# Reordering the start and the end of a graph-attention layer: a spread by a matrix product, copies of two pairs first, mixes first in the tail

### Which function is being tuned?

```
sums   = adj @ x
attn_a = sigmoid([sums, x] @ Wa.T + ba);  attn_b = sigmoid([sums, x] @ Wb.T + bb)
h      = x @ W_sa
scores = (h @ a_sa[:256])[:, None] + (h @ a_sa[256:])[None, :]
e      = where(adj != 0, exp(-leaky_relu(scores, 0.01)), 0)
x_a    = (e / (sum(e, axis=1) + 1e-5)) @ h
x_b    = adj @ (x @ W_gcnb) + b_gcnb
out    = layernorm(x + sigmoid(attn_a * x_a + attn_b * x_b))
```

### Which lines change?

At the start, the vector a is loaded as one row of 2 KB, ahead of W_sa, where it was loaded broadcast to all 128 partitions (256 KB). PE spreads it by a product of a row of ones with it, into PSUM, ahead of its warm-up, from where DVE reads it. The warm-up is 20 transposes in one place, where it was 16 and then 8 more after the spread of vecs. The first adj piece (1 MB) is loaded as two halves with a semaphore each. PE transposes the first two pairs ahead of the spread of the left scores. ACT copies both pairs plain before it does anything with the scores, and scales both before the first e_hi. The low part of x's first group (4 tiles) is formed on GpSimd, tile by tile, and no longer on DVE. DVE forms the edge weights of both pairs and the first e_lo ahead of the second group's low part of x.

At the end, DVE mixes all four last blocks before the statistics of the first of them; the last residual sum and the last normalisation are on DVE, where they were on GpSimd and on ACT.

```diff
-WARM_UP = 16
+WARM_UP = 20
...
-        a_bc = early[:, 0:2 * d]
+        a_row = early[0:1, 0:2 * d]
...
+            def load_first_piece():
+                for i in range(2):
+                    ms = slice(2 * i * P, 2 * (i + 1) * P)
+                    sp.dma_start(raw[:, 0, :, ms], adj_v[0, 0, :, :, ms]).then_inc((first_half_loaded, adj_loaded[0])[i], 16)
...
+            sp.dma_start(a_row, a_sa[0:1, :]).then_inc(a_loaded, 16)
             sp.dma_start(w_raw[:, TO_H, :, 0:d], w_sa.rearrange("(k p) n -> p k n", p=P)).then_inc(w_sa_loaded, 16)
-            sp.dma_start(a_bc[:, :], a_sa[0, :].partition_broadcast(P)).then_inc(a_loaded, 16)
             for g in range(GROUPS):
                 load_x(g)
-                load_piece(g)
+                if g == 0:
+                    load_first_piece()
+                else:
+                    load_piece(g)
...
+            def spread_a():
+                pe.wait_ge(ones_zeroth, 1)
+                pe.wait_ge(a_loaded, 16)
+                nc.tensor.matmul(acc[E0][:, :], ones_f[0:1, :], a_row, start=True, stop=True).then_inc(a_in_psum, 1)
...
+                if k == 0:
+                    pe.wait_ge(first_half_loaded, 16)
+                elif k == 1:
+                    pe.wait_ge(adj_loaded[0], 16)
+                elif k % 2 == 0:
...
-                if c == 0:
-                    pe.wait_ge(x_lo_ready, t + 1)
+                if c == 0 and t < GROUP:
+                    pe.wait_ge(x0_lo_ready, t + 1)
+                elif c == 0:
+                    pe.wait_ge(x_lo_ready, t // GROUP)
...
+            spread_a()
             pe.wait_ge(ident_ready, 2)
             for _ in range(WARM_UP):
                 nc.tensor.transpose(post_bank[1][:, 0:P], ident_f[:, :], ident_f[:, :])
             spread_vecs()
-            for _ in range(WARM_UP // 2):
-                nc.tensor.transpose(acc[E1][:, 0:P], ident_f[:, :], ident_f[:, :])
-            spread_s_left(0)
             transpose_adj(0)
             transpose_adj(1)
+            spread_s_left(0)
             sum_adj_pair(0)
...
-            def high_x(g):
-                act.wait_ge(x_loaded[g], 16)
-                ts = slice(g * GROUP, (g + 1) * GROUP)
+            def high_x(first, tiles):
+                act.wait_ge(x_loaded[first // GROUP], 16)
+                ts = slice(first, first + tiles)
...
-            high_x(0)
+            high_x(0, 2)
+            high_x(2, 2)
+            copy_adj(0)
+            copy_adj(1)
+            row_of_w(0)
+            exps(0)
+            scale_adj(0)
+            scale_adj(1)
...
-                if k == 0:
-                    row_of_w(0)
-                copy_adj(k)
-                if k in (0, 2, 4, 6):
-                    exps(k // 2)
-                scale_adj(k)
+                if k >= 2:
+                    copy_adj(k)
+                    if k in (2, 4, 6):
+                        exps(k // 2)
+                    scale_adj(k)
...
-                if k in (0, 2, 4):
-                    high_x(k // 2 + 1)
+                if k in (2, 4):
+                    high_x((k // 2 + 1) * GROUP, GROUP)
...
                 high_e(k)
+                if k == 0:
+                    high_x(GROUP, GROUP)
...
-                if b == BLOCKS - 1:
-                    normalise(LAST * BLOCKS)
-            for b in range(1, BLOCKS):
+            for b in range(BLOCKS - 1):
                 normalise(LAST * BLOCKS + b)
...
-            dve.wait_ge(a_loaded, 16)
+            dve.wait_ge(a_in_psum, 1)
...
-                                                   in1=a_bc[:, side * d:(side + 1) * d], scale=1.0, scalar=0.0,
+                                                   in1=acc[E0][:, side * d:(side + 1) * d], scale=1.0, scalar=0.0,
...
-            low_x(0)
...
-                edge_weights(2 * k)
-                edge_weights(2 * k + 1)
+                if k == 0:
+                    for u in range(4):
+                        edge_weights(u)
+                    low_e(0)
+                elif k >= 2:
+                    edge_weights(2 * k)
+                    edge_weights(2 * k + 1)
...
-                low_e(k)
+                if k:
+                    low_e(k)
...
-            mix_block(LAST, 0)
-            mix_block(LAST, 1)
+            for b in range(BLOCKS):
+                mix_block(LAST, b)
             statistics(LAST * BLOCKS)
-            mix_block(LAST, 2)
             statistics(LAST * BLOCKS + 1)
-            mix_block(LAST, 3)
             shift_of(LAST * BLOCKS)
+            dve.wait_ge(sig_ready, T)
+            nc.vector.tensor_tensor(y_buf(T - 1), x_sb[:, T - 1, :], mix_buf(T - 1), ALU.add).then_inc(last_y_ready, 1)
+            shift_of(LAST * BLOCKS + 1)
             statistics(LAST * BLOCKS + 2)
-            shift_of(LAST * BLOCKS + 1)
             statistics(LAST * BLOCKS + 3)
             shift_of(LAST * BLOCKS + 2)
-            shift_of(LAST * BLOCKS + 3)
+            dve.wait_ge(rstd_ready, T)
+            nc.vector.tensor_scalar(out_buf(T - 1), y_buf(T - 1), mean_var[:, T - 1, 0:1], rstd[:, T - 1, :],
+                                    ALU.subtract, ALU.mult).then_inc(last_out_ready, 1)
...
+            nc.gpsimd.memset(ones_f[:, :], 1.0).then_inc(ones_zeroth, 1)
...
+            for t in range(GROUP):
+                pool.wait_ge(x_hi_ready, t // 2 + 1)
+                nc.gpsimd.tensor_tensor(x_parts[:, LO, t, :], x_sb[:, t, :], x_parts[:, HI, t, :].bitcast(F32),
+                                        ALU.subtract).then_inc(x0_lo_ready, 1)
...
-            for q in range(LAST * BLOCKS + 1, T):
+            for q in range(LAST * BLOCKS + 1, T - 1):
                 residual(q)
                 deviation(q - 1)
+            deviation(T - 2)
             deviation(T - 1)
```

More of the change, by code:

```diff
@@ L131, in build @@
         x_loaded = [sem(f"x_loaded{g}") for g in range(GROUPS)]
+        first_half_loaded = sem("first_half_loaded")
         adj_loaded = [sem(f"adj_loaded{i}") for i in range(RAW_SLOTS)]
@@ L135, in build @@
         ones_ready = sem("ones_ready")
+        ones_zeroth = sem("ones_f_ready")
         vecs_ready = sem("vecs_ready")
@@ L139, in build @@
         x_lo_ready = sem("x_lo_ready")
+        x0_lo_ready = sem("x0_lo_ready")
+        a_in_psum = sem("a_in_psum")
         dots_ready = [sem("left_dots_ready"), sem("right_dots_ready")]
@@ L179, in build @@
         y_ready = sem("y_ready")
+        last_y_ready = sem("last_y_ready")
+        last_out_ready = sem("last_out_ready")
         stats_ready = sem("stats_ready")
@@ L259, in store @@
             def store(q):
-                sp.wait_ge(out_ready, q + 1)
+                if q < T - 1:
+                    sp.wait_ge(out_ready, q + 1)
+                else:
+                    sp.wait_ge(last_out_ready, 1)
                 sp.dma_start(out_v[q, :, :], out_buf(q)).then_inc(out_stored[q % 2], 16)
@@ L298, in transpose_adj @@
                 piece = piece_of(2 * k)
-                if k % 2 == 0:
+                if k == 0:
[3 more added lines that the diff above has]
+                elif k % 2 == 0:
                     pe.wait_ge(adj_loaded[piece % RAW_SLOTS], 16 * (piece // RAW_SLOTS + 1))
@@ L634, in low_x @@
             def low_x(g):
-                dve.wait_ge(x_hi_ready, g + 1)
+                dve.wait_ge(x_hi_ready, g + 2)
                 ts = slice(g * GROUP, (g + 1) * GROUP)
                 nc.vector.tensor_tensor(x_parts[:, LO, ts, :], x_sb[:, ts, :], x_parts[:, HI, ts, :].bitcast(F32),
-                                        ALU.subtract).then_inc(x_lo_ready, GROUP)
+                                        ALU.subtract).then_inc(x_lo_ready, 1)
             def low_w():
@@ L702, in statistics @@
             def statistics(q):
-                dve.wait_ge(y_ready, q + 1)
+                if q < T - 1:
+                    dve.wait_ge(y_ready, q + 1)
+                else:
+                    dve.wait_ge(last_y_ready, 1)
                 nc.vector.bn_stats(stats[:, q, :], y_buf(q)).then_inc(stats_ready, 1)
@@ L794, in _ @@
             nc.gpsimd.memset(minus_half[:, :], -0.5)
-            nc.gpsimd.memset(ones_f[:, :], 1.0)
             pool.wait_ge(ident_ready, 2)
```

### What does the profiler show before the change?

One profiled execution on the slowest core, in us unless ns is written; L12 is line 12 of the kernel. 1 busy time (PEld: TensorE's weight loads), 2 busy tenths in 40 slices (PEclk: granted clock), 3 DMA queues, 4 the chain that ended last, 5 costly groups with the idle time before them and its releaser, 6 DMA issues.

```text
span 220.2 us, 3528 instructions
## 1 busy us (share of the span) xinstructions
PE 203.9 (93%) x1180; PEld 168.2 (76%) x1180; DVE 160.5 (73%) x399; ACT 147.4 (67%) x262; POOL 50.1 (23%) x76
## 2 busy tenths in 40 slices
PE   6659999999999999999999899999999899999950
PEld 5547888888888888887888688887888688888850
DVE  0779998978797777767887696747776575658663
ACT  2196968788775858587853859587853858574544
POOL 3010111111002423231204323220213322222053
PEclk9996999999999999999999999999999999999995
DMA  5979999999535989496515969655008265554002
GB/s 157 373 269 366 350 291 306 313 291 288 129 138 195 237 173 286 92 248 157 167 50 213 251 139 233 173 118 98 0 24 269 45 119 119 97 109 100 31 0 95
DMA packets 19441, 39.15 MB, mean 178 GB/s; under 512 B 2016, under 2 KB 7008, under 8 KB 19424
## 3 DMA queue, kind: packets, MB, share of 16 engines
q0 software_dynamic: 4608, 16.78, 35.1%
q1 hardware_dynamic: 14816, 22.16, 29.7%
HBM read 20.06 MB, written 2.10 MB: 101 GB/s over the span
## 4 chain that ended last, share of the span: by engine, by line
PE 74%; DVE 9%; ACT 6%; issue 5%; DMA 2%; POOL 2%; POOLq 0%; SPq 0%; DVEq 0%
PE acc L321 23%; PE acc L337 22%; PE acc L345 11%; PE post_bank L365 7%; PE tp_bank L308 6%; ACT a_t L449 2%; DVE e_t L606 2%; DMA early<-in_L_gnn_a_sa_dram 2%; ACT e_hi L464 1%; DVE t_lo L631 1%; DVE den_parts L620 1%; PE post_bank L293 1%; POOL rstd L811 1%; POOL raw L807 1%; ACT aq_t L457 1%
## 5 line engine op out<-in xcount | busy, mean ns | idle before, releaser
L321 PE MATMUL acc<-a_t,x_parts 128*128 128x512 f32 x256 | 65.5, 398 | 4.3 <-ACT a_t L449 3.5
L337 PE MATMUL acc<-e_hi,x_parts 128*128 128x512 f32 x256 | 66.8, 403 | 0.0
L606 DVE SCALAR_TENSOR_TENSOR e_t<-w_row,p_col,aq_t 128x512 f32<-128x512 f32 x64 | 45.2, 749 | 21.9 <-ACT aq_t L457 20.1
L321 PEld LDWEIGHTS acc<-a_t,x_parts 128*128 128x128 f32 x256 | 47.2, 190 | 14.9 <-DVE x_parts L637 3.4
L337 PEld LDWEIGHTS acc<-e_hi,x_parts 128*128 128x128 f32 x256 | 46.0, 190 | 8.2
L464 ACT ACTIVATE e_hi<-e_t 128x1024 fp32r<-128x1024 f32 x32 | 33.9, 1061 | 20.8 <-DVE e_t L606 20.1
L614 DVE TENSOR_TENSOR e_lo<-e_t,e_hi 128x1024 fp32r<-128x1024 f32 x32 | 39.1, 1222 | 9.4 <-ACT e_hi L464 9.4
L457 ACT ACTIVATE aq_t<-tp_bank,q_col 128x512 f32<-128x512 bf16 x64 | 40.8, 700 | 0.1
L449 ACT ACTIVATE a_t<-tp_bank 128x512 fp32r<-128x512 bf16 x64 | 34.6, 595 | 5.7 <-PE tp_bank L308 4.9
L345 PE MATMUL acc<-e_lo,x_parts 128*128 128x512 f32 x128 | 34.5, 391 | 0.0
L819 POOL DMA_DIRECT2D den_parts<-e_t x24 | 20.9, 871 | 32.8 <-DVE e_t L606 25.8
(11 more groups left out here) (85 smaller groups left out, 182.4 us busy)
## 6 DMA issues: line engine op xcount, KB each, us to landing
raw<-in_adj_dram SPq DMA_DIRECT2D x16, 1024.0 KB, 9.6
den_parts<-e_t POOLq DMA_DIRECT2D x32, 512.0 KB, 4.8
x_sb<-in_x_dram SPq DMA_DIRECT2D x4, 512.0 KB, 10.1
out_dram<-y_out SPq DMA_DIRECT2D x12, 128.0 KB, 1.7
out_dram<-raw SPq DMA_DIRECT2D x4, 128.0 KB, 1.7
w_raw<-in_L_gnn_W_sa_dram SPq DMA_DIRECT2D x1, 256.0 KB, 2.7
early<-in_L_gnn_a_sa_dram SPq DMA_DIRECT2D x1, 256.0 KB, 4.4
w_raw<-in_L_gnn_W_gcnb_dram SPq DMA_DIRECT2D x1, 256.0 KB, 11.0
```

Of the source, the lines that this page charges most:

```text
L321: mm = nc.tensor.matmul(acc[A0 + h][:, :], x_parts[:, part, t, h * P:(h + 1) * P], a_t[:, u % A_SLOTS, :], start=(t == 0 and part == HI), ...
L337: nc.tensor.matmul(acc[E0 + h][:, :], x_parts[:, part, t, h * P:(h + 1) * P], e_hi[:, k % E_PAIRS, i, :], start=(t == 0 and part == HI), s ...
L606: nc.vector.scalar_tensor_tensor(out=e_t[:, k % E_PAIRS, i, :], in0=w_row[:, c, :], scalar=p_col[:, u % T:u % T + 1], in1=aq_t[:, u % AQ_S ...
```

### How fast was the old version?

| | before |
|---|---|
| time, median of 3 runs | 222.27 us (221.11 to 222.46) |
| the profiled execution, its time and span | 222.06 us, span 220.2 us |
| PE busy | 203.9 us, 93% of the span |
| DVE busy | 160.5 us, 73% |
| ACT busy | 147.4 us, 67% |
| POOL busy | 50.1 us, 23% |
| share of PE in the chain that ended last | 74% |
| mean ACT copy of a pair's e_t to e_hi | 1.061 us |
| granted PE clock, stretch 17 to 21 us | 0.60 |
| granted PE clock, stretch 21 to 40 us | 0.99 to 1.00 |

### What happened to the run time?

Run time stayed within half a per cent, down by 0.33%.

| | before | with the change |
|---|---|---|
| time, median of 20 runs | 222.18 us (220.97 to 222.62) | 221.32 us (220.49 to 221.77) |
| ratio to before, 95% interval | | 0.9967 (0.9956 to 0.9978) |
| the profiled execution, its time and span | 222.06 us, span 220.2 us | 221.48 us, span 219.7 us |

The account below looks back on a forecast made before the run. PE, almost without a gap from 17 us, was taken as the bound, so its lead reaches the end. A gain of 2.4 us less 0.3 us in the tail takes 2.1 us off 222.27: 220.1 us, range 218.3 to 222.0.

Parts of the forecast that it names:

- PE would get some 4 us ahead: At the start: with both pairs' copies ahead of the scores, the first two pairs' adj products run back to back from about 12 us.
- DVE and ACT hold part of it: Third pair's edge weights at about 23.4 us instead of 23.60, fourth pair's products at about 26.5 us instead of 28.86.
- A gain of 2.4 us that PE keeps: From the fourth pair's products on: PE starts them 2.4 us earlier and carries that lead to the end.
- the spread of vecs would come 0.7 us late: At the start: behind 20 warm-up transposes, the spread of vecs starts about 0.7 us after its 7.34 us, delaying the scores equally.
- DVE's work up to the third pair's edge weights is nearly unchanged: At the start, on DVE: its total work up to there hardly changes, so these weights come at about 23.4 instead of 23.60 us.
- The tail's loss: At the end: statistics move about 0.8 us back and the last normalisation ends at about 218.4 instead of 218.07 us, losing 0.3 us.
- The rival, that PE's clock would fall again in its new wait: Before the fourth pair: PE's wait lowers its clock and late scores hold DVE 0.7 us back, giving about 222.4 us; no chance of its own.

### Why was the prediction wrong: the lead was there, but PE did not keep it?

The main cause of the small gain is that DVE's stream of work hardly moved. PE got 4.15 us ahead of the kernel before at the third pair, but at the end of the first chunk it has to wait for the sum of the denominators (den_sum), which DVE ends at 65.34 us instead of 66.12, only 0.78 us earlier. In the kernel before this sum lay ready 0.53 us before PE took it. PE's lead there comes down to 1.25 us, about the two together. This was shown by a run: with the dots of x's later groups cut from 256 to 32 columns (scores left incomplete), which takes only DVE's time away, den_sum ended at 61.73 us, PE kept 4.4 us to the last pair, and the kernel took 218.47 us, against 221.32 with the change as it is. The same cut in the kernel before gave 221.43 us (ratio 0.9975, 0.9948 to 1.0003), and left PE's pace unchanged in the run that was traced (36.98 us from the third to the tenth pair, against 36.97). The second cause is the new tail, which cost more than the forecast 0.3 us: with the old tail put back alone the kernel took 220.65 us.

Point by point:

- That PE would get some 4 us ahead was right (4.15 us), as was the next step, that DVE and ACT hold part of it: the third pair's edge weights came at 23.38 us (forecast 23.4), the fourth pair's products at 26.51 us (forecast 26.5).
- "A gain of 2.4 us that PE keeps" is the step that failed. The lead was 2.35 us at the fourth pair, and then 1.73 at the tenth and 1.16 at the eleventh, the first behind the first chunk's denominators. After the wait before the fourth pair was found, the forecast took PE as the limit of all that followed, since the kernel before showed PE without a gap. But such a row says only that PE was the latest; it says nothing of how much time the others had in hand. That was a fraction of a microsecond: from the fourth to the ninth pair DVE formed the low part of the edge weights (e_lo) only 0.5 to 0.6 us earlier than before, and DVE and ACT set PE's pace wherever PE's lead exceeded their lead plus the old slack. The forecast should have carried a second pair of numbers, den_sum ready at 66.12 us and taken at 66.65 us, which the trace of before has.
- That the spread of vecs would come 0.7 us late was half wrong: it started 0.44 us later (7.78 us), but took 0.60 us instead of 1.11, so that DVE's dots began at 8.41 instead of 8.49 us and the scores were not late. The first edge weights came late all the same, at 14.15 instead of 13.84 us, for another reason: PE spreads the left scores only after the second pair's transposes, for which it waits 0.85 us for the second half of the first adj piece, and ACT copies the second pair plain first.
- That DVE's work up to the third pair's edge weights is nearly unchanged was wrong, and that they still came at the forecast time was luck in part. From DVE's first instruction to that point it was busy 13.76 us instead of 15.04 (the low part of x, 1.23 us, is gone), but it started 1.45 us earlier and idled 2.5 us more. The low part of x stood before an idle stretch of 0.99 us; taking it away only lengthened the idle stretch before the first edge weights, to 2.52 us.
- The tail's loss was forecast as 0.3 us. It is 0.37 us at the last operation and another 0.37 us behind it in the traces. With the old tail put back alone, the kernel took 220.65 us, ratio 0.994 (0.9916 to 0.9964), some 0.6 us less than the whole change.
- The rival, that PE's clock would fall again in its new wait, did not come: the granted clock is 1.00 from 17 to 29 us, where in the traced run of before it was 0.60 between 17 and 21 us. How much of the gain is this clock, no run isolates; ten runs of before with a mean clock of 0.987 to 0.991, from another set of runs, have a median of 221.69 us, only 0.37 us above the changed kernel's.

The sum as measured in the traces: 2.35 us at the fourth pair, less 1.1 us to DVE and ACT, less 0.37 us in the tail, is 0.87 us at the last operation; less the 0.37 us behind it, 0.5 us are left, the difference of the spans. The medians differ by 0.86 us; that this is near the number at the last operation is chance, since the traced run of before (222.06 us) lies below its median and that of the changed kernel (221.48 us) above its own. With the old order of the first two pairs put back and the rest of the change kept, the kernel took 222.68 us, ratio 1.0044 (1.0028 to 1.0061): no gain is left without that order, although that run's profile also shows a slower warm-up, which delayed the scores by about 1.3 us, so that its loss is not the order's alone.

The obvious remedy, giving DVE's three other low parts of x to GpSimd, made the kernel slower than before (223.53 us). DVE's small instruction that clips the scores stood still beside GpSimd's work: twice to the end of four tiles (2.67 and 2.64 us instead of 0.17), once only to the end of the running tile (0.63 us). Together that is 5.4 us more of DVE, where 3.66 us were taken off. The Trainium skill, page "SBUF — State Buffer", section "Who interferes with whom", has a rule for this: DVE and GpSimd share a port pair, taken as an exclusive lock, by DVE where its instruction runs in a mode with two ports, which it lists as possible for `tensor_scalar`. The trace agrees in kind, though no run shows which mode the clip ran in: the clip is a `tensor_scalar` between SBUF tiles and waited, while the dots, with one operand in SBUF and one in PSUM, stayed at 0.42 us beside the same GpSimd work.

### What carries over to other kernels?

When an engine runs without a gap, read from the trace how long its inputs lie ready before it takes them, at each place where streams meet: a lead gained on that engine survives only up to that slack plus what the other engines gain themselves (here 0.53 and 0.78 us). Work taken off an engine just before a stretch in which it idles only lengthens the idle time; look for the stretch where it has no gap. When work is moved to an engine that shares something with the relieved one, look at the small instructions beside it, not only at the moved ones.

### What did the runs show of the hardware that was not expected?

- A DVE instruction of 0.17 us beside a row of four GpSimd instructions, of some 0.7 to 1.0 us each and issued back to back, did not wait the same each time. Two that began during the first of the four waited to the end of the row (2.67 and 2.64 us); one that began during the third did not wait for the fourth (0.63 us). No run here says what decides it.
- The 20 warm-up transposes took between 3.81 us (the changed kernel) and 4.53 us (two of its variants) in the six traces that have them, with the same instructions ahead of them and a granted clock of 1.00 at both ends of that range. With one trace of each it is open whether this belongs to the variant or to the run, and why.
- In the kernel with the old order of the pairs, PE idled 2.42 us before the second pair and then ran its eight products in 2.08 us at a granted clock of 1.00, where the kernel before took 3.08 us behind a wait of 1.99 us; its granted clock was 0.50 from 18 to 21 us, the lower of the two levels (1.2 GHz of 2.4). A wait of that length alone does not bring the slow clock.
